# Strips one unit ahead on GpSimd, and the first PSUM copy of each chunk in two steps, in a fused involution, window attention and spectral filter kernel

## The chip, the cores and the metric

The kernel runs on one core of one Trainium2 chip. The metric is the device time of one execution in microseconds (us). Three runs of the kernel before gave 2949.04, 2952.10 and 2955.05 us; the median is 2952.1 us.

## The reference

The input x is 4 images of 128 channels and 64 by 64 pixels, float32. Two layers follow one another:

```python
x = x + involution(group_norm(x))       # a 7x7 kernel of dilation 2 per pixel and group of 16 channels
t = tokens(x)                           # 4 x 4096 tokens of 128 channels
t = t + window_attention(layer_norm(t)) # 4 heads, windows of 64, causal
t = t + sum_i weights[i] * stu(layer_norm(t)[:, :T // frac_i], ...)  # frac = 1, 2, 4, 8
x = image(t)
```

The kernel of the involution is itself computed from the pixel: `ker = w_span @ (w_reduce @ x + b_reduce) + b_span`. `stu` convolves the sequence with 16 long filters (by FFT in the reference, with the signal and with its alternating-sign twin), multiplies each of the results with a 128x128 matrix (`M_phi_plus`, `M_phi_minus`), adds them, and adds a three-tap convolution with `M_u`.

## The kernel before, in words

The program has four stages with a barrier between them. Every engine has an order of its own, written out by hand, and they meet in semaphores (`wait_ge` and `then_inc`). The change touches the first stage and the last.

**Stage 1, the involution (lines 405 to 805).** The work is cut into 16 units: 4 images, and in each the 4 parities of row and column, since a dilation of 2 never mixes parities. A unit passes through these steps:

- GpSimd writes the unit's *strips* (L535): three instructions that normalise one parity of the image from `X` into `strip[:, u % 2]`, one of two buffers. From the third unit on it waits first for `t_mm` to reach 8 (u - 1), that is, until TensorE has read the whole of the unit that used this buffer before.
- TensorE does the unit's `reduce` (L582, `psW<-strip,wrT`), which ScalarE (L659) and VectorE (L768) bring to `red`. Then `kernels` for 8 groups (L593) make the per-pixel kernels, which VectorE copies to `band` (L776).
- For 8 rows r of blocks TensorE does `windows` (transposes, L605, `psX<-weights,strip`), ScalarE copies them (L665), and `involve` (L618, `psM<-wide,win`) multiplies windows by kernels. VectorE adds the result to `X` (L786).

`unit(b, cl, another)` sets TensorE's order. While it does the windows and involutions of unit u it also makes the kernels of unit u+1: `reduce(b, cl + 1)` stands at r = 1, the eight `kernels` at r = 3 to 7, and at r = 7 the first `windows` of unit u+1. Units 0 to 11 are three passes of a hardware loop of four units (`pe.Fori`); units 12 to 15 are written out.

GpSimd has a second task in the same loop over u: the *sums*. For the last stage it combines the matrices `m_plus` and `m_minus` of filter u (L543, L547, L550, nine instructions on `mt`). They wait for the raw matrices (`raw_in`), for the store of the sums before (`mats_out`), and for `mt_max`, the maximum that VectorE takes of the sums before (L793, `largest`), which VectorE does at r = 5 of the unit. SyncE loads the raw matrices and stores the sums (L496, L498). `largest` of unit u waits for all the sums of unit u.

In GpSimd's order before, the loop body is: strips of u, sums of u.

**Stage 4, the long convolutions (lines 1477 to 1812).** The frequencies are cut into chunks, and the work runs in four groups (one for each `frac`) of 48, 24, 12 and 12 chunks. Each chunk is eight units u = 0..7:

- TensorE: `conv` (L1657) multiplies filter spectra by signal spectra into `psC[:, u % 2]`, a two-deep PSUM buffer of 1024 columns.
- ScalarE: `filtered_out` (L1748) copies it as float16 to the high half of `Y[:, s]` (s is the chunk's parity).
- VectorE: `filtered_out` (L1792) takes the remainder to the low half of `Y[:, s]`. It frees `psC` (`y_lo`).
- TensorE: `mixdown` (L1677) in eight parts of 12 matmuls multiplies `Y` by the matrices `M` into `psZ[:, s]`. Part p reads the rows 4p to 4p+3 of the 32 rows of `Y`, from all eight units of its chunk. ScalarE copies `psZ` out (L1757, `mixed_out`).

TensorE's order interleaves chunks. While it does the convs of chunk c it does the mixdown of chunk c-1: conv u is followed by part u-1. Part 7 has no conv left and stands behind conv u = 0 of the next chunk. So conv u = 0 of chunk c is followed by part 7 of chunk c-2, the last chunk that filled the same half `Y[:, s]`, then come conv u = 1 and part 0 of chunk c-1, conv u = 2 and part 1, and so on. So ScalarE's copy of u = 0 of chunk c writes the half of `Y` that part 7 still reads, and waits for it with `m_used`, which TensorE raises after every second part:

```python
act.wait_ge(c_mm, UNITS * c + u + 1)
if u == 0:
    act.wait_ge(m_used, 4 * c + 4)
```

`conv` of unit u waits until VectorE is done with the unit that used the same PSUM buffer, two units back: `pe.wait_ge(y_lo, 8 * c + u + 1)`, with `y_lo` starting at 2. The first two chunks of each group stand outside the loop; for them the wait on `m_used` is met in advance. That leaves 96 - 8 = 88 chunks in loops.

Of the kernel before, what the change touches and what calls it, by code (L numbers as in the profile page):

```python
# [10 lines left out]
ACT = mybir.ActivationFunctionType  # L11
# [40 lines left out]
NK = 16  # L52
# [38 lines left out]
def program(nc, x, w_reduce, b_reduce, w_span, b_span, w_qkv, w_proj, b_proj,  # L91
# [23 lines left out]
    with top:  # L115
# [22 lines left out]
        scales = sb("scales", [P, 3])  # L138
# [269 lines left out]
        with st1:  # L408
# [66 lines left out]
            UNITS = 4 * B  # L475
# [8 lines left out]
            with nc.Block() as block:  # L484
# [17 lines left out]
                def _(pool):  # L502
# [21 lines left out]
                    pool.wait_ge(x_in, 16 * B)  # L524
                    pool.wait_ge(gnorm, 1)

                    for u in range(UNITS):

                        b, hp, wp = u // 4, u // 2 % 2, u % 2
                        if u >= 2:  # L530
                            pool.wait_ge(t_mm, 8 * (u - 1))
                        for first, n, col, cols in ((0, 1, 3, 7), (1, 6, 0, 10), (7, 1, 0, 7)):
                            at = b * T + hp * IMG + wp + 2 * (4 * first - 3 + col)
                            src = bass.AP(X, at, [[B * T, P], [8, n], [2 * IMG, 32], [2, cols]])
                            nc.gpsimd.tensor_scalar(strip[:, u % 2, first:first + n, 3:35, col:col + cols], src, dstat[:, 2, b:b + 1],  # L535
                                                    dstat[:, 4, b:b + 1], ALU.mult, ALU.add).then_inc(strip_ready, 1)

                        pool.wait_ge(raw_in, 32 * (u + 1))
                        if u:
                            pool.wait_ge(mats_out, 16 * u)  # L540
                            pool.wait_ge(mt_max, u)
                        for q in range(2):
                            nc.gpsimd.tensor_tensor(mt[:, :, q], m_raw[:, 0], m_raw[:, 1],  # L543
                                                    ALU.subtract if q else ALU.add).then_inc(raw_used, 1)
                        pool.wait_ge(raw_used, 2 * (u + 1))
                        for e in range(NE):
                            nc.gpsimd.tensor_scalar(mt[:, e], mt[:, e], mix[:, e, u:u + 1], None, ALU.mult).then_inc(mt_step, 1)  # L547
                        for e in range(1, NE):
                            pool.wait_ge(mt_step, u * (2 * NE - 1) + NE + e - 1)
                            nc.gpsimd.tensor_tensor(mt[:, e], mt[:, e], mt[:, e - 1], ALU.add).then_inc(mt_step, 1)  # L550
# [927 lines left out]
        with st4:  # L1478
# [66 lines left out]
            with nc.Block() as block:  # L1545
# [53 lines left out]
                def _(pool):  # L1599
                    def load_matrices(g):  # L1600
                        for c in range(4):
                            if g.n:
                                pool.wait_ge(m_used, 8 + 4 * (g.chunk - 1) + c + 1)
                            cut = slice(c * NK // 2, (c + 1) * NK // 2)
                            pool.dma_start(M[:, :, cut].rearrange("p h m c -> p h (m c)"), mats16[g.set, :, :, c * (NK // 2 * P):(c + 1) * (NK // 2 * P)]).then_inc(m_in[c], 16)  # L1605

# [28 lines left out]

                @block.tensor
                def _(pe):
                    pe.sem_inc(m_used, 8)

                    def conv(g, j, s, u):  # L1640

# [19 lines left out]
                    def mixdown(g, j, s, part):  # L1661
# [8 lines left out]
                        for kq in range(4 * part, 4 * part + 4):  # L1670
# [3 lines left out]
                            for mh, yh in ((0, 0), (0, 1), (1, 0)):  # L1674
# [3 lines left out]
                                                        bass.AP(Y, first, [[8 * YP, P], [across, 2], [XS, 2], [2, XS // 2]]),  # L1678
                                                        start=(kq == 0 and not mh and not yh), stop=(kq == 2 * NK - 1 and mh == 1),
                                                        skip_group_check=True)  # L1680
                        if part % 2:
                            last.then_inc(m_used, 1)

                    def transposes(g, x):
                        if x == 0:
# [42 lines left out]
                                transposes(g, x + 1)  # L1728
                            inverse(g, x)

                def filtered(s, half, u):

                    par, wg = u % 2, u // 2
                    per = XS // 4
                    src = psC[:, par].rearrange("p (x z) -> p z x", z=2 * NK)
                    return Y[:, s, half, par, :, wg * per:(wg + 1) * per], src

                @block.scalar
                def _(act):
                    act.sem_inc(z_out, 2)  # L1740

                    def filtered_out(g, j, s, u):
                        c = g.chunk + 2 * j + s
                        act.wait_ge(c_mm, UNITS * c + u + 1)
                        if u == 0:
                            act.wait_ge(m_used, 4 * c + 4)
                        dst, src = filtered(s, 0, u)
                        nc.scalar.activation(dst, src, ACT.Copy, scale=scales[:, 0:1]).then_inc(y_hi, 1)  # L1748

                    def mixed_out(g, j, s):  # L1750
                        c = g.chunk + 2 * j + s
                        act.wait_ge(m_used, 8 + 4 * c + 4)
                        n = B * g.segs
                        src = psZ[:, s, 0:COLS].rearrange("p (o r w x) -> p o w x r", o=2, w=g.bins, r=2)
                        for po in range(2):
                            at = g.z_at + po * n * DFT_N + (2 * j + s) * (2 * g.bins)
                            last = nc.scalar.activation(bass.AP(area, at, [[20480, P], [2, g.bins], [DFT_N, n], [1, 2]]),  # L1757
                                                        src[:, po], ACT.Copy, scale=scales[:, 2:3])
                        last.then_inc(z_out, 1)
# [24 lines left out]
                def _(dve):  # L1784
                    dve.sem_inc(y_lo, 2)

                    def filtered_out(g, j, s, u):
                        c = g.chunk + 2 * j + s
                        dve.wait_ge(y_hi, UNITS * c + u + 1)
                        low, src = filtered(s, 1, u)  # L1790
                        high, _ = filtered(s, 0, u)
                        nc.vector.scalar_tensor_tensor(out=low, in0=src, scalar=scales[:, 0:1], in1=high, op0=ALU.mult,  # L1792
# [42 lines left out]
```

## Time and profile before

| what | value |
|---|---|
| median of three runs | 2952.1 us |
| the profiled execution, its own time | 2950.39 us |
| its span, first to last instruction | 2948.7 us |
| TensorE matmul busy | 2453.0 us, 83% |
| VectorE busy | 1717.4 us, 58% |
| ScalarE busy | 1418.0 us, 48% |
| GpSimd busy | 464.9 us, 16% |
| mean granted TensorE clock | 0.934 of full |
| DMA, mean over the span | 83 GB/s |

The span falls short of the execution's own time by 1.7 us, which lie around it. Stage 1's units run from about 128 us to 645 us of the span; stage 4 from about 1269 us to the end. Busy shares are means over stages: GpSimd's 16% says nothing on whether TensorE waits for it in stage 1. For that one reads who waited for whom, and then the instructions in order of time around one such wait.

In the rows, PE is TensorE's matmuls, PEld its weight loads, ACT ScalarE, DVE VectorE, POOL GpSimd, SPq SyncE's queue. An entry in brackets is the time that the engine stood idle before the instruction, and what ended that; "issue" is idle time that ended without any release that the profile shows.

### The profile page before, as it was taken

To read this page: it belongs to the slowest core of one execution; us is meant where nothing else is said; L and a number is where in the kernel's file an instruction comes from. 1 tells how busy PE (TensorE), PEld (TensorE's weight loads), DVE (VectorE), ACT (ScalarE), POOL (GpSimd) and SP (SyncE) were. 2 spreads that over 40 slices of the span, in tenths; PEclk is the share of its full clock that TensorE was granted. 3 is DMA by queue.
4 is the path that set the end of the run, shared out by engine and by line. 5 is a ranking of instruction groups with operands and counts; after the bars stand their busy time and mean duration, and the time that the engine had idled before them with its cause. 6 is when DMAs were issued, how large, how long until landed. Compare 5 with 4: busy or idle time off the path is not lost.

```text
span 2948.7 us, 79061 instructions
## 1 busy us (share of the span) xinstructions
PE 2453.0 (83%) x34045; PEld 1960.0 (66%) x34045; DVE 1717.4 (58%) x2320; ACT 1418.0 (48%) x1738; POOL 464.9 (16%) x429
## 2 busy tenths in 40 slices
PE   2277777776899589838999999999999999899898
PEld 1266656664666444327777778778788888788787
DVE  4645544567778833425666666664466664564664
ACT  1022222246676603525666665664466664564563
POOL 1433333320232008720000000000100000000000
PEclk9588888989999999959999999999999999899999
DMA  5011111103600027994333333334333334444121
GB/s 193 26 32 32 31 32 45 32 24 103 160 3 3 3 99 283 330 317 129 64 73 73 73 71 65 70 73 108 111 56 63 63 62 95 67 56 85 32 28 36
DMA packets 172841, 243.45 MB, mean 83 GB/s; under 512 B 45685, under 2 KB 109527, under 8 KB 169879
## 3 DMA queue, kind: packets, MB, share of 16 engines
q1 hardware_dynamic: 160807, 184.70, 27.7%
q0 software_dynamic: 11824, 55.58, 5.5%
q8 instruction: 177, 2.90, 0.4%
q14 instruction: 33, 0.27, 0.0%
HBM read 176.21 MB, written 105.07 MB: 95 GB/s over the span
## 4 chain that ended last, share of the span: by engine, by line
PE 45%; DVE 5%; ACT 4%; DMA 3%; SPq 1%; issue 0%; POOL 0%; DVEq 0%; POOLq 0%
PE psZ L1677 31%; PE psC L1657 11%; DVE Y L1792 4%; ACT Y L1748 4%; PE psZ L1702 3%; DMA area<-ufreq 2%; PE psT L1691 1%; DMA xo<-spill 1%; SPq L1570 0%; SPq L1567 0%; SPq L1568 0%; POOL area L1632 0%; POOL out_x L1628 0%; ACT zT L1765 0%; ACT area L1757 0%
## 5 line engine op out<-in xcount | busy, mean ns | idle before, releaser
L1792 DVE SCALAR_TENSOR_TENSOR Y<-psC,scales,Y 128x1024 f16<-128x1024 f32 x768 | 976.4, 1283 | 557.6 <-ACT Y L1748 557.6
L1677 PE MATMUL psZ<-Y,M 128*128 128x256 f16 x9216 | 1170.6, 275 | 0.0
L1748 ACT ACTIVATE Y<-psC,scales 128x1024 f16<-128x1024 f32 x768 | 844.9, 1113 | 646.9 <-PE psC L1657 452.1
L1677 PEld LDWEIGHTS psZ<-Y,M 128*128 128x128 f16 x9216 | 868.1, 96 | 149.6
L1657 PE MATMUL psC<-F,area 128*128 128x64 f16 (+2 forms) x6144 | 482.6, 223 | 152.2 <-DVE Y L1792 86.2
L1657 PEld LDWEIGHTS psC<-F,area 128*128 128x128 f16 (+1 forms) x6144 | 364.4, 99 | 220.7 <-DVE Y L1792 115.6
L665 ACT ACTIVATE win<-psX 100x1024 f32<-100x1024 f32 x128 | 131.1, 1024 | 221.6 <-PE psX L605 221.6
L1605 POOL DMA_DIRECT2D M<-mats x16 | 11.5, 720 | 1362.7 <-PE psZ L1677 1344.4
L776 DVE COPY wide<-psW 100x1024 f32<-100x1024 f32 x128 | 152.3, 1220 | 42.9 <-PE psW L593 41.6
L605 PE MATMUL psX<-weights,strip 128*100 128x128 f32 x1024 | 147.3, 291 | 24.3 <-issue 14.6
L768 DVE SCALAR_TENSOR_TENSOR red<-psW,bred_n,red 32x1024 f16<-32x1024 f32 x16 | 20.5, 1281 | 218.3 <-ACT red L659 218.3
L605 PEld LDWEIGHTS psX<-weights,strip 128*100 128x100 f32 x1024 | 118.6, 138 | 36.5 <-issue 23.1
L582 PE MATMUL psW<-strip,wrT 128*96 128x256 f32 x128 | 62.7, 646 | 87.5 <-POOL strip L535 87.5
L593 PE MATMUL psW<-red,taps 98*100 98x64 f16 x2048 | 114.1, 215 | 2.2 <-DVE red L768 0.9
L618 PEld LDWEIGHTS psM<-wide,win 100*32 100x32 f32 x8192 | 86.0, 112 | 36.4 <-issue 33.0
L618 PE MATMUL psM<-wide,win 100*32 100x32 f32 x8192 | 101.1, 201 | 10.1 <-DVE wide L776 5.7
L593 PEld LDWEIGHTS psW<-red,taps 98*100 98x100 f16 x2048 | 105.3, 130 | 6.3 <-DVE red L768 1.3
L1052 POOL TENSOR_SCALAR_AFFINE_SELECT shared<-shared 64x1024 f32<-64x1024 f32 x64 | 73.0, 1140 | 230.1 <-ACT shared L1166 228.0
L1810 DVE TENSOR_TENSOR xo<-psZ,xo 128x256 f32<-128x256 f32 x64 | 27.1, 424 | 130.9 <-PE psZ L1702 113.5
L582 PEld LDWEIGHTS psW<-strip,wrT 128*96 128x96 f32 x128 | 29.3, 244 | 109.0 <-issue 86.6
L1365 PE MATMUL psA<-XN,mu 128*128 128x512 f32 (+1 forms) x240 | 91.0, 539 | 11.0 <-DVE mu L1433 8.5
L1395 PE MATMUL psF<-shared 128*128 128x512 f32 x192 | 90.0, 603 | 11.5 <-DVE shared L1471 10.7
(222 smaller groups left out, 2377.0 us busy)
## 6 DMA issues: line engine op xcount, KB each, us to landing
area<-ufreq SPq DMA_DIRECT2D x84, 512.0 KB
ufreq<-shared SPq DMA_DIRECT2D x48, 512.0 KB, 5.6
area<-ufreq SPq DMA_DIRECT2D x168, 128.0 KB
filt_rows<-filt SPq DMA_DIRECT2D x12, 1152.0 KB
F<-filt_rows SPq DMA_DIRECT2D x48, 288.0 KB
ufreq<-ufreq POOLq DMA_DIRECT2D x1, 12288.0 KB, 58.5
X<-in_x SPq DMA_DIRECT2D x4, 2048.0 KB, 15.1
mats<-mt SPq DMA_DIRECT2D x16, 512.0 KB, 3.3
```

Of the source, the lines that this page charges most:

```text
L582: last = nc.tensor.matmul(psW[0:3 * CR, cl % 2, m * 4 * BLKS:(m + 1) * 4 * BLKS], wrT[:], src, start=True, stop=True, skip_group_check=True)
L593: last = nc.tensor.matmul(psW[0:WINP, (cl + 1 + g) % 2, at * BLKS:(at + 1) * BLKS], taps[:, g, at], red[:, cl % 2, at * BLKS:(at + 1) * BL ...
L605: last = nc.tensor.transpose(psX[0:WINP, nb * P:(nb + 1) * P], flat[:, nb, 40 * r:40 * r + WINP], ident[:])
L618: last = nc.tensor.matmul(bank[32 * ct:32 * ct + 32, :, r % 2 * 4:r % 2 * 4 + 4, nb * 4:nb * 4 + 4], win[:, r % 2, nb, 32 * ct:32 * ct + 3 ...
L665: nc.scalar.activation(win[:, r % 2].rearrange("p n c -> p (n c)"), psX[0:WINP], ACT.Copy).then_inc(t_out, 1)
L776: nc.vector.tensor_copy(band[:, cl % 2, :, g], src).then_inc(w_out, 1)
L1365: last = nc.tensor.matmul(psA[:, t % 2, c0:c1], mu[:, ne - 1, a], XN[:, b, lo:lo + 2 * (c1 - c0) - 1:2], start=(a == 0), stop=(a == AR - 1))
L1395: last = nc.tensor.matmul(psF[:, f % 2, half], fwd[:, d * P:(d + 1) * P], uT[:, p % 2, half * CH:(half + 1) * CH], start=True, stop=True)
L1657: last = nc.tensor.matmul(psC[:, par, at:at + n], U[:, w, par, b], Fs[:, w, :, 1 - par:3 - par], start=True, stop=True, skip_group_check=True)
L1677: last = nc.tensor.matmul(psZ[:, s, 0:COLS], M[:, mh, kq], bass.AP(Y, first, [[8 * YP, P], [across, 2], [XS, 2], [2, XS // 2]]), start=(kq ...
L1748: nc.scalar.activation(dst, src, ACT.Copy, scale=scales[:, 0:1]).then_inc(y_hi, 1)
L1792: nc.vector.scalar_tensor_tensor(out=low, in0=src, scalar=scales[:, 0:1], in1=high, op0=ALU.mult, op1=ALU.subtract).then_inc(y_lo, 1)
```

## The change

Two edits that have nothing to do with each other.

**GpSimd, stage 1.** The strips become a function `strips(u)`. GpSimd writes the strips of unit 0, and then in each round the strips of u+1 ahead of the sums of u. The waits and the instructions are the same; only their order on GpSimd differs.

**ScalarE, stage 4.** `KEPT` is 4, the rows of `Y` that one part of the mixdown reads. ScalarE's copy of u = 0 becomes two instructions: rows 0 to 27 when part 6 of chunk c-2 is done, and rows 28 to 31 when its part 7 is done. For this TensorE raises `m_used` after each part (16 at the start instead of 8, and all waits on it are recounted), and VectorE's wait on `y_hi` counts nine copies per chunk and stands behind both steps.

```diff
-                    for u in range(UNITS):
+                    def strips(u):
...
                             nc.gpsimd.tensor_scalar(strip[:, u % 2, first:first + n, 3:35, col:col + cols], src, dstat[:, 2, b:b + 1],
                                                     dstat[:, 4, b:b + 1], ALU.mult, ALU.add).then_inc(strip_ready, 1)
+
+                    strips(0)
+                    for u in range(UNITS):
+                        if u + 1 < UNITS:
+                            strips(u + 1)
...
-                                pool.wait_ge(m_used, 8 + 4 * (g.chunk - 1) + c + 1)
+                                pool.wait_ge(m_used, 16 + PARTS * (g.chunk - 1) + 2 * (c + 1))
...
-                    pe.sem_inc(m_used, 8)
+                    pe.sem_inc(m_used, 16)
...
-                        if part % 2:
-                            last.then_inc(m_used, 1)
+                        last.then_inc(m_used, 1)
...
-                def filtered(s, half, u):
+                def filtered(s, half, u, rows=slice(0, 2 * NK)):
...
-                    return Y[:, s, half, par, :, wg * per:(wg + 1) * per], src
+                    return Y[:, s, half, par, rows, wg * per:(wg + 1) * per], src[:, rows]
+
+                KEPT = 2 * NK // PARTS
+                STEPS_OF = [(slice(0, 2 * NK - KEPT), slice(2 * NK - KEPT, 2 * NK))] + [(slice(0, 2 * NK),)] * (UNITS - 1)
+                HI = UNITS + 1
...
-                        if u == 0:
-                            act.wait_ge(m_used, 4 * c + 4)
-                        dst, src = filtered(s, 0, u)
-                        nc.scalar.activation(dst, src, ACT.Copy, scale=scales[:, 0:1]).then_inc(y_hi, 1)
+                        for n, rows in enumerate(STEPS_OF[u]):
+                            if u == 0:
+                                act.wait_ge(m_used, PARTS * (c + 1) - 1 + n)
+                            dst, src = filtered(s, 0, u, rows)
+                            nc.scalar.activation(dst, src, ACT.Copy, scale=scales[:, 0:1]).then_inc(y_hi, 1)
...
-                        act.wait_ge(m_used, 8 + 4 * c + 4)
+                        act.wait_ge(m_used, 16 + PARTS * (c + 1))
...
-                        dve.wait_ge(y_hi, UNITS * c + u + 1)
+                        dve.wait_ge(y_hi, HI * c + u + 2)
```

GpSimd's order in stage 1, from the first strips on. `strip` are the strips (three instructions a unit), `mt` the sums. Before:

```order
L535 TENSOR_SCALAR strip<-X,dstat 128x32x7
L535 TENSOR_SCALAR strip<-X,dstat 128x6x320
L535 TENSOR_SCALAR strip<-X,dstat 128x32x7
L543 TENSOR_TENSOR mt<-m_raw 128x4x128 x2
L547 TENSOR_SCALAR mt<-mt,mix 128x256 x4
L550 TENSOR_TENSOR mt<-mt 128x256 x3
L535 TENSOR_SCALAR strip<-X,dstat 128x32x7
```

Now, from the same place:

```order
L535 TENSOR_SCALAR strip<-X,dstat 128x32x7
L535 TENSOR_SCALAR strip<-X,dstat 128x6x320
L535 TENSOR_SCALAR strip<-X,dstat 128x32x7 x2
L535 TENSOR_SCALAR strip<-X,dstat 128x6x320
L535 TENSOR_SCALAR strip<-X,dstat 128x32x7
L548 TENSOR_TENSOR mt<-m_raw 128x4x128 x2
L552 TENSOR_SCALAR mt<-mt,mix 128x256 x4
L555 TENSOR_TENSOR mt<-mt 128x256 x3
L535 TENSOR_SCALAR strip<-X,dstat 128x32x7
```

Two units' strips now stand ahead of the first sums, and from there the strips of u+1 stand between the sums of u-1 and those of u.

ScalarE's order in stage 4, from the top of a group's loop body (the first two chunks stand ahead of it). `Y<-psC` are the copies, `area<-psZ` is `mixed_out`. Before:

```order
L1748 ACTIVATE Y<-psC,scales 128x32x32
L1744 REGISTER_ALU
L1748 ACTIVATE Y<-psC,scales 128x32x32
L1752 ISA
L1757 ISA
L1757 ACTIVATE area<-psZ,scales 128x4x16x2
```

Now:

```order
L1759 ACTIVATE Y<-psC,scales 128x28x32
L1759 ACTIVATE Y<-psC,scales 128x4x32
L1754 REGISTER_ALU
L1759 ACTIVATE Y<-psC,scales 128x32x32
L1763 ISA
L1768 ISA
L1768 ACTIVATE area<-psZ,scales 128x4x16x2
```

The copy of u = 0 has become one of 28 rows and one of 4 rows of 32 columns; everything behind it keeps its order. TensorE, VectorE and SyncE issue the same instructions in the same order as before.

## Rows read from the trace of the kernel before

**Rows 1.** The page: busy us, share of the span and instructions of each engine.

```profile
PE 2453.0 (83%) x34045; PEld 1960.0 (66%) x34045; DVE 1717.4 (58%) x2320; ACT 1418.0 (48%) x1738; POOL 464.9 (16%) x429
```

**Rows 2.** Waits, 155 to 650 us: who for whom, us in total, times, longest.

```profile
PE psW L582 <- POOL strip L535: 82.6, 12, 7.3
```

**Rows 3.** Timeline around one such wait: start us, us, what [idle before].

```profile
329.44 1.06 PE L605 MATMUL psX<-weights,strip 128*100 128x128 f32 x8
333.46 2.51 POOL L543 TENSOR_TENSOR mt<-m_raw 128x512 f32<-128x512 f32 x2 [20.17 <-DVE mmax L793]
336.07 3.62 POOL L547 TENSOR_SCALAR mt<-mt,mix 128x256 f32<-128x256 f32 x4
339.77 2.32 POOL L550 TENSOR_TENSOR mt<-mt 128x256 f32<-128x256 f32 x3
342.08 3.44 POOL L535 TENSOR_SCALAR strip<-X,dstat 128x224 f32<-128x224 f32 x3
345.65 3.93 PE L582 MATMUL psW<-strip,wrT 128*96 128x256 f32 x8 [7.25 <-POOL strip L535]
363.94 1.21 DVE L793 TENSOR_REDUCE mmax<-mt 128x1024 f32 x1
```

**Rows 4.** Timeline of TensorE: one reduce that did not wait, the first and last that did.

```profile
151.36 3.86 PE L582 MATMUL psW<-strip,wrT 128*96 128x256 f32 x8
157.33 1.08 PE L605 MATMUL psX<-weights,strip 128*100 128x128 f32 x8 [0.54 <-ACT win L665]
183.16 3.93 PE L582 MATMUL psW<-strip,wrT 128*96 128x256 f32 x8 [7.25 <-POOL strip L535]
189.83 1.08 PE L605 MATMUL psX<-weights,strip 128*100 128x128 f32 x8 [0.42 <-ACT win L665]
606.28 3.93 PE L582 MATMUL psW<-strip,wrT 128*96 128x256 f32 x8 [7.29 <-POOL strip L535]
613.02 1.08 PE L605 MATMUL psX<-weights,strip 128*100 128x128 f32 x8 [0.42 <-ACT win L665]
```

**Rows 5.** Timeline: idle time of TensorE ended by "issue", and the next strips.

```profile
241.30 0.33 PE L618 MATMUL psM<-wide,win 100*32 100x32 f32 x14 [1.16 <-issue]
276.15 1.95 PE L605 MATMUL psX<-weights,strip 128*100 128x128 f32 x8 [7.01 <-issue]
276.71 3.53 POOL L535 TENSOR_SCALAR strip<-X,dstat 128x224 f32<-128x224 f32 x3
281.63 3.86 PE L582 MATMUL psW<-strip,wrT 128*96 128x256 f32 x8
```

**Rows 6.** Waits, whole span: us in total, times, longest.

```profile
ACT Y L1748 <- PE psZ L1677: 194.0, 88, 15.0
```

**Rows 7.** Timeline of stage 4 where a new chunk begins.

```profile
1412.31 0.60 PE L1657 MATMUL psC<-F,area 96*128 96x256 f16 x4
1412.75 1.53 PE L1677 MATMUL psZ<-Y,M 128*128 128x256 f16 x12
1414.32 2.12 ACT L1748 ACTIVATE Y<-psC,scales 128x1024 f16<-128x1024 f32 x2 [2.05 <-PE psZ L1677]
1415.46 2.48 DVE L1792 SCALAR_TENSOR_TENSOR Y<-psC,scales,Y 128x1024 f16<-128x1024 f32 x2 [1.88 <-ACT Y L1748]
1416.80 0.33 PEld L1657 LDWEIGHTS psC<-F,area 96*128 96x128 f16 x4 [1.01 <-DVE Y L1792]
```

**Rows 8.** Groups by shape: instructions of ScalarE, xcount, busy us, mean ns, idle before.

```profile
L1748 ACT ACTIVATE Y<-psC,scales 128x1024 f16<-128x1024 f32 x768 | 844.9, 1113 | 646.9 <-PE psC L1657 452.1 <-PE psZ L1677 194.0
L1757 ACT ACTIVATE area<-psZ,scales 128x128 f32 x176 | 55.4, 376 | 0.0
L1196 ACT ACTIVATE shared<-psG 128x512 f32<-128x512 f32 x32 | 19.1, 598 | 14.2 <-PE psG L1082 14.2
```

**Rows 9.** Windows: length, PE, PEld, DVE, ACT, POOL busy (count), granted clock, DMA.

```profile
313.40:317.20 3.80, 3.77 (x9) 2.15 (x10) 0.00 (x0) 0.00 (x0) 0.00 (x0) 0.50 0.27 79
1340.00:2040.00 700.00, 667.39 (x5854) 559.59 (x5854) 465.80 (x367) 426.06 (x458) 0.00 (x0) 1.00 0.36 71
```

## The prediction
> **What bounds the kernel now.** I read the page first: matmuls are busy for 83% of the span, GpSimd for 16%, ScalarE for 48% [rows 1]. These means cannot price either edit; what counts is whether TensorE, the busiest engine, waits for what is moved. So I read the waits next. In stage 1 TensorE's `reduce` waited 12 times for GpSimd's strips, 82.6 us in all [rows 2]. The timeline shows why: GpSimd stood idle for 20.17 us, did the sums from 333.46 us, and only then, at 342.08 us, the strips of the next unit; TensorE had been at the `reduce` since 345.65 - 7.25 = 338.40 us [rows 3]. The strips themselves had been free to start since TensorE's last `windows` of the unit that used the buffer, which ended at 329.44 + 1.06 = 330.50 us [rows 3].
>
> In stage 4 ScalarE's first copy of a chunk waited 88 times for the mixdown [rows 6], once per chunk in a loop. The timeline of one chunk shows the chain: conv u = 0 was done at 1412.31 + 0.60 = 1412.91 us, but the copy began at 1414.32, right behind part 7 (1412.75 + 1.53 = 1414.28). VectorE follows at 1415.46, and conv u = 2, which needs this PSUM buffer, at 1416.80, its weight load after 1.01 us of idling [rows 7]. Between 1340 and 2040 us TensorE's matmuls are busy 667.39 of 700 us [rows 9]; nearly all the rest is this one pause per chunk. Both edits therefore aim at time on TensorE's path.
>
> **GpSimd's order, waits.** No instruction is added or removed. The strips of u+1 can start at 330.50 us, and take 3.44 us [rows 3], so they are ready at about 334.0, 4.4 us before TensorE asks for them. The wait goes entirely, 82.6 us over 12 units. I check who is behind. The sums are queued behind the strips and their wait: they start at about 334.0 instead of 333.46 and, at 342.08 - 333.46 = 8.6 us, end at 342.6. Then comes SyncE's queue, which stores them and loads the next raw matrices, some 0.5 us later than before. VectorE's `largest`, which stands ahead of two copies of kernels, needs the sums; it came at 363.94 us [rows 3] and comes 7.25 us earlier, at 356.7, 14 us after the sums. GpSimd's work per unit, 8.6 + 3.4 = 12 us, is half of the 24.6 us that a unit takes without the wait (from 151.36 us to 183.16 - 7.25 = 175.91 us [rows 4]). So nothing of GpSimd is late next.
>
> There are 15 reduces of later units, and 12 waits. The second unit's never waited (151.36 us [rows 4]). Two stand behind the jump back of TensorE's loop: at 276.15 us it had idled 7.01 us with no releaser, the strips were written meanwhile (276.71 + 3.53 = 280.24) and `reduce` followed at 281.63 without waiting [rows 5]. These pauses are not the strips' and stay.
>
> **GpSimd's order, the clock.** Behind a 7 us wait the granted clock is 0.50, the 1.2 GHz level, for as long as `reduce` lasts [rows 9], and in some units beyond. The reduce itself hardly shows it: 3.93 us against 3.86 us where nothing waited [rows 4]. Its followers do. From the start of `reduce` to the second `windows` behind it, it is 157.33 - 151.36 = 5.97 us without a wait, and 6.67 (from 183.16) to 6.74 us (from 606.28) in the first and last of the 12 [rows 4]. The twelve excesses over 5.97, read in the same way, lie between 0.06 and 0.78 us and add up to 4.9 us. They go with the wait, since TensorE then comes from busy work. Stage 1: 82.6 + 4.9 = **87.5 us**. The bounds are 66 us (a pause of the kind of the 1.16 us at 241.30 [rows 5], plus the clock's part, left in place of each wait: 82.6 - 12 x 1.4) and 87.5 us.
>
> **ScalarE's two steps.** Step 1 copies 896 of 1024 columns. It may begin at 1412.95 us and takes at most the 1.11 us of the whole copy [rows 8], so it ends by 1414.06, before part 7 ends at 1414.28: it is hidden behind the mixdown. Step 2 copies 128 columns from PSUM and starts where the whole copy did. No row has its exact form. The nearest by size is L1757, 128 columns, 376 ns; above it, 512 columns take 598 ns [rows 8]; below it, the line through 598 ns at 512 and 1113 ns at 1024 columns gives 212 ns at 128. I take 376 ns, since it has the size, the engine and the source in PSUM. VectorE then starts 1.113 - 0.376 = 0.74 us earlier, and conv u = 2 with it, as the weight load has 1.01 us to give. 88 x 0.74 = 65.1 us. By the bounds it is 88 x (1.113 - 0.598) = 45 us to 88 x (1.113 - 0.212) = 79 us.
>
> What it costs: ScalarE gets 96 more instructions. In the loops they lie in idle time (ScalarE is busy 426 of 700 us [rows 9]). In the 8 chunks outside the loops, where no part 7 is waited for, VectorE gets its signal up to 0.26 us later (0.376 less the 0.11 us that step 1 is shorter); one start per group has TensorE waiting for that, so 4 x 0.26, some 1 us. Semaphore increments of TensorE ride on matmuls and cost nothing that I can price. Stage 4: 65.1 - 1 = **64 us**.
>
> Next in the chunk would be late: weight load of conv u = 2, still idle by 1.01 - 0.74 = 0.27 us. ScalarE's copy of u = 2 had idle time of its own before it. The loads of signal and filter for a chunk are issued a whole chunk ahead and DMA is at a share of 0.36 [rows 9]; with 14.6 us a chunk instead of 15.3 that covers them.
>
> The Trainium skill, "VectorE: DVE Perf Modes", section "The TRN2 errata", speaks against such a split: every ScalarE instruction pays a fixed cost, so many small ones are worse than a large one. Its table (172 cycles plus one per column from PSUM, at 1.2 GHz) makes step 2 an estimated 250 ns; L1757's 376 ns is above that. By the table the gain of stage 4 would be 88 x 0.86, some 76 us less 1, instead of 64.
>
> **The sum.** 87.5 + 64 = 151.5 us from the profiled execution's 2950.4 us gives **2799 us**. The median of the three runs is 2952.1, 1.7 us above the profiled one; that difference is within their spread. What a measurement of this kernel can tell from no change is about 0.2%, 6 us.
>
> **The rivals.**
>
> *A cheaper second step.* If L1757 is dear because it writes pairs of float32 at a large stride, step 2 costs nearer the line's 212 ns, and conv u = 2 comes 0.90 us earlier. That is 79 - 1 instead of 64 us, and 2785 us. For it: the two nearest shapes of larger size lie on that line. Against: 128 columns are measured at 376. The skill's table lies between, at 2788 us. 14%.
>
> *Code loading takes the place of the strips.* TensorE pauses 7.01 us at the loop's jump and 1.16 us once inside the loop, with no releaser in the trace [rows 5]. If its instruction stream was only kept up by the waits, each of the 12 leaves a pause. At 1.2 us each the time is 2799 + 14 = 2813; if the whole wait is only replaced, 2799 + 82.6 = 2882. Against it: the unit from 151.36 us to the next wait and the one from 281.63 us ran without a pause between them as long as that. "Runtime: NRT & Kernel Launch" of the Trainium skill, section "Instruction fetch mechanics", says that loading is sequential and mostly hidden, and that a taken branch out of the loaded pages stalls. The 7.01 us at the jump agree; by that rule no pause is added elsewhere. 10%, nearly all of it at the small price.
>
> *The second step is as dear as the first copy*, by its wait or by the short pieces it reads: stage 4 gives nothing, 2799 + 65 = 2864 us. 5%.
>
> *The strips do not move.* If something else held GpSimd until the sums (the t_mm count reaching it later than TensorE's record), stage 1 gives nothing: 2799 + 87.5 = 2886 us. GpSimd was idle from 313.3 to 333.46 us, so little speaks for it. 3%.
>
> *The clock falls in stage 4: slower than before.* The pause that goes is TensorE's only one per chunk. If the granted clock, 1.00 now, does not hold without it, the 88 chunks of 14.6 us, 1285 us, grow. The point where it eats all 151.5 us is 1285 / (1285 + 151.5) = 0.89 of full; at 0.85 the time would be 2799 + 227 = 3026 us. For it there is no row. Against it: over 700 us with matmuls busy for 95% the clock is 1.00 [rows 9]. 2%.
>
> **How the numbers follow.** The forecast as summed has 66%, the cheaper step 14%, code loading 10%, the dear step 5%, strips that do not move 3%, the fallen clock 2%. The range from 2780 to 2840 us takes in the forecast's bounds (2950.4 - 87.5 - 78 = 2785 at the bottom, 2950.4 - 66 - 44 = 2840 at the top), the cheaper step and the small price of code loading; about 14% lies outside. All cases but the last lie far more than 0.2% below the time before: faster 0.97, same 0.01, slower 0.02.
>
> **What would show it.** In the waits, `reduce` waiting for the strips at most once, at the start. In the timeline, GpSimd's strips ahead of the sums, `reduce` directly behind `involve`, a granted clock of 1.00 over it, 24.6 us a unit. The two pauses of 7 us at the jumps still there. In stage 4, a copy of 896 columns overlapping part 7, one of 128 columns behind it at 0.38 us, VectorE 0.03 us behind that, 14.6 us a chunk, and an idle weight load of about 0.3 us. The prediction is wrong if pauses ended by "issue" appear ahead of the reduces, if the small copy takes over 0.6 us, if conv u = 2 waits for something else, or if the clock in stage 4 falls below 1.00.

## The result, and the profile after

The changed kernel takes 2802.65 us (median of four runs, 2802.39 to 2807.84) against 2951.82 us for the kernel before (four runs, 2949.04 to 2955.05). The ratio is 0.9501, with a 95% interval from 0.9487 to 0.9515. The forecast was 2799 us with a range from 2780 to 2840: the time lies inside, 4 us above the forecast. The profiled execution has a span of 2800.6 us.

On the page, the busy time of the engines has hardly moved, as no work was taken away; only ScalarE's rose, by 33 us, as it has 96 more instructions. The span became shorter under it (busy us, share of the span, instructions; compare [rows 1]).

```profile
PE 2448.8 (87%) x34045; PEld 1951.4 (70%) x34045; DVE 1718.2 (61%) x2320; ACT 1450.9 (52%) x1834; POOL 466.6 (17%) x429
```

**Stage 1.** The waits between 124 and 600 us of the changed kernel (who for whom, us in total, times, longest). Against the 82.6 us in 12 waits of [rows 2], one wait is left, that of the very first reduce, which was there before too. GpSimd now waits for TensorE's transposes (L610, L605 before) instead of the other way round:

```profile
PE psW L587 <- POOL strip L535: 4.9, 1, 4.9
POOL strip L535 <- PE psX L610: 212.1, 14, 28.0
```

The timeline of one unit (start us, us, what, [idle before]), to be laid beside [rows 3]:

```profile
301.86 3.59 POOL L535 TENSOR_SCALAR strip<-X,dstat 128x224 f32<-128x224 f32 x3 [12.30 <-PE psX L610]
...
305.40 2.52 POOL L548 TENSOR_TENSOR mt<-m_raw 128x512 f32<-128x512 f32 x2
...
309.58 3.86 PE L587 MATMUL psW<-strip,wrT 128*96 128x256 f32 x8
...
315.55 1.08 PE L610 MATMUL psX<-weights,strip 128*100 128x128 f32 x8 [0.54 <-ACT win L670]
```

The strips are written 4.1 us ahead of the reduce, the sums follow, and the reduce has no bracket: it did not wait. From its start to the second `windows` behind it, it is now 5.97 us here too. So it is in 13 of the 15 reduces of later units. The other two, at 336.27 and 445.19 us, each follow a pause of 1.44 us that no release ended; there it is 6.34 and 6.49 us, and the granted clock over the reduce is 0.67 and 0.71. Windows of the two stages show the rest (length, PE, PEld, DVE, ACT, POOL busy with counts, granted clock, DMA). First, over the reduce and over all of stage 1, in the changed kernel:

```profile
309.60:313.40 3.80, 3.80 (x12) 1.59 (x11) 0.00 (x0) 0.40 (x1) 3.56 (x6) 1.00 0.00 0
129.50:557.90 428.40, 389.64 (x11392) 321.16 (x11393) 246.84 (x288) 147.34 (x144) 185.83 (x190) 0.96 0.14 42
```

and the whole of stage 1 in the kernel before:

```profile
128.30:645.00 516.70, 396.18 (x11392) 331.99 (x11393) 246.62 (x288) 148.11 (x144) 184.05 (x190) 0.86 0.12 35
```

Stage 1 is 516.7 - 428.4 = 88.3 us shorter. TensorE does the same 11392 matmuls in 389.64 us busy instead of 396.18, at a mean clock of 0.96 instead of 0.86. Of the 88.3 us, 82.6 us are the waits and 0.8 us the pauses without a releaser, whose five long ones are shorter (16.8 us, 17.6 before). What remains, 4.9 us, is put down to the clock; it is a remainder and not a measurement. The busy time fell by 6.5 us, part of which lay beside pauses that TensorE has anyway.

**Stage 4.** The timeline at the head of a chunk in the changed kernel, to be laid beside [rows 7]:

```profile
1338.58 1.53 PE L1682 MATMUL psZ<-Y,M 128*128 128x256 f16 x12
1338.88 1.01 ACT L1759 ACTIVATE Y<-psC,scales 128x896 f16<-128x896 f32 x1 [0.78 <-PE psC L1662]
...
1339.95 0.60 PE L1662 MATMUL psC<-F,area 96*128 96x256 f16 x4
1340.15 1.55 ACT L1759 ACTIVATE Y<-psC,scales 128x128 f16<-128x128 f32 x2 [0.27 <-PE psZ L1682]
...
1340.39 1.53 PE L1682 MATMUL psZ<-Y,M 128*128 128x256 f16 x12
1340.55 2.47 DVE L1803 SCALAR_TENSOR_TENSOR Y<-psC,scales,Y 128x1024 f16<-128x1024 f32 x2 [1.13 <-ACT Y L1759]
1341.88 0.33 PEld L1662 LDWEIGHTS psC<-F,area 96*128 96x128 f16 x4 [0.26 <-DVE Y L1803]
1341.89 0.61 PE L1662 MATMUL psC<-F,area 96*128 96x256 f16 x4
```

The matmuls of the same conv u = 2 before, one chunk ahead of [rows 7]:

```profile
1401.48 0.61 PE L1657 MATMUL psC<-F,area 96*128 96x256 f16 x4 [0.72 <-DVE Y L1792]
```

The first line is part 7 of the mixdown. Step 1 lies beside it and ended at 1339.89 us, before part 7 did (1340.11 us). The ACT row at 1340.15 us begins with step 2; the whole copy of u = 1 is merged into it. The weight load of conv u = 2 idled 0.26 us instead of 1.01, and its matmuls, which had idled 0.72 us, have no bracket any more. Conv u = 1 of this chunk and of the next start 14.57 us apart (1339.95 and 1354.52 us); before, conv u = 2 of two chunks started 15.32 us apart (1401.48 and 1416.80 us). The groups by shape of ScalarE give the sizes (xcount, busy us, mean ns, idle before), and a window the density:

```profile
L1759 ACT ACTIVATE Y<-psC,scales 128x1024 f16<-128x1024 f32 x672 | 748.4, 1114 | 379.9 <-PE psC L1662 372.1
...
L1759 ACT ACTIVATE Y<-psC,scales 128x896 f16<-128x896 f32 x96 | 96.7, 1007 | 147.8 <-PE psC L1662 147.8
```

```profile
1250.00:1950.00 700.00, 698.94 (x6080) 586.79 (x6078) 471.59 (x377) 451.81 (x520) 5.10 (x8) 1.00 0.40 80
```

Matmuls are busy in 698.94 of 700 us, against 667.39 in [rows 9]. From the first conv to the end stage 4 went from 2948.7 - 1268.8 = 1679.9 to 2800.6 - 1182.0 = 1618.6 us, 61.3 us less. What lies between the stages took 623.8 us before and 624.1 us after. The sum is closed: 88.3 + 61.3 - 0.3, less 1.25 us by which the first reduce started later (it starts between 128.0 and 129.6 us in all the profiles), are the 148.1 us between the two spans.

### The profile page after: what moved, and what is told of

The parts are those of the page before. It is cut to its first block, busy times and chain, and to the rows that moved or that the text cites. A ratio compares the mean times of both kernels' runs of the same rounds, so it can differ in the third digit from the quotient of the medians.

```text
span 2800.6 us, 79157 instructions
## 1 busy us (share of the span) xinstructions
PE 2448.8 (87%) x34045; PEld 1951.4 (70%) x34045; DVE 1718.2 (61%) x2320; ACT 1450.9 (52%) x1834; POOL 466.6 (17%) x429
## 4 chain that ended last, share of the span: by engine, by line
PE 51%; DMA 5%; SPq 1%; DVE 1%; ACT 1%; issue 0%; POOL 0%; DVEq 0%; POOLq 0%
PE psZ L1682 35%; PE psC L1662 12%; DMA area<-ufreq 4%; PE psZ L1706 3%; PE psT L1695 1%; DMA xo<-spill 1%; DVE Y L1803 1%; SPq L1575 1%; ACT Y L1759 0%; SPq L1573 0%; SPq L1572 0%; POOL area L1637 0%; POOL out_x L1633 0%; ACT zT L1776 0%; ACT area L1768 0%
## 5 line engine op out<-in xcount | busy, mean ns | idle before, releaser
L1759 ACT ACTIVATE Y<-psC,scales 128x1024 f16<-128x1024 f32 (+2 forms) x864 | 878.7, 1019 | 551.7 <-PE psC L1662 519.9
L670 ACT ACTIVATE win<-psX 100x1024 f32<-100x1024 f32 x128 | 131.0, 1023 | 217.4 <-PE psX L610 217.4
L781 DVE COPY wide<-psW 100x1024 f32<-100x1024 f32 x128 | 152.3, 1219 | 41.2 <-PE psW L598 39.4
L610 PE MATMUL psX<-weights,strip 128*100 128x128 f32 x1024 | 140.9, 282 | 22.9 <-issue 12.5
L610 PEld LDWEIGHTS psX<-weights,strip 128*100 128x100 f32 x1024 | 113.6, 133 | 35.8 <-issue 21.6
L1400 PE MATMUL psF<-shared 128*128 128x512 f32 x192 | 90.1, 603 | 11.3 <-DVE shared L1476 10.4
L535 POOL TENSOR_SCALAR strip<-X,dstat 128x224 f32<-128x224 f32 (+1 forms) x48 | 57.1, 1203 | 239.9 <-PE psX L610 212.1
L1706 PE MATMUL psZ<-inv,zT 128*128 128x256 f32 x384 | 93.3, 381 | 2.5 <-DVE xo L1821 1.4
## 6 DMA issues: line engine op xcount, KB each, us to landing
area<-ufreq SPq DMA_DIRECT2D x168, 128.0 KB
```

What stands on the lines that cost most here:

```text
L610: last = nc.tensor.transpose(psX[0:WINP, nb * P:(nb + 1) * P], flat[:, nb, 40 * r:40 * r + WINP], ident[:])
L670: nc.scalar.activation(win[:, r % 2].rearrange("p n c -> p (n c)"), psX[0:WINP], ACT.Copy).then_inc(t_out, 1)
L781: nc.vector.tensor_copy(band[:, cl % 2, :, g], src).then_inc(w_out, 1)
L1400: last = nc.tensor.matmul(psF[:, f % 2, half], fwd[:, d * P:(d + 1) * P], uT[:, p % 2, half * CH:(half + 1) * CH], start=True, stop=True)
L1706: last = nc.tensor.matmul(psZ[:, y % 2, 0:SEG], zT[:, y % 2, d * P:(d + 1) * P], inv[:, d], start=(d == 0), stop=(d == DB - 1), skip_group ...
```

## The experiments

All times stand against runs of the kernel before on the same chip; ratios are to those. Stage lengths are from the profiles: stage 1 from the first reduce to the memset that opens the next stage, stage 4 from the first conv to the end.

### Each edit alone

`strips_only` is the kernel before with GpSimd's order of the change, `steps_only` the kernel before with everything of the change in stage 4:

```diff
-                    for u in range(UNITS):
+                    def strips(u):
...
+                    strips(0)
+                    for u in range(UNITS):
+                        if u + 1 < UNITS:
+                            strips(u + 1)
```

```diff
-                        if u == 0:
-                            act.wait_ge(m_used, 4 * c + 4)
...
+                        for n, rows in enumerate(STEPS_OF[u]):
+                            if u == 0:
+                                act.wait_ge(m_used, PARTS * (c + 1) - 1 + n)
...
```

> The kernel before with GpSimd's new order alone. Theory (the two edits lie in stages that do not meet, and each gives what its own waits gave): stage 1, from the first reduce to the end, is 88.3 us shorter, as in the changed kernel (516.7 us before, 428.3 us changed), so 2951.8 - 88 = 2864 us. Rival (part of the gain needs both edits, or comes from the program's layout): more than 5 us away from 2864 us.

Measured: 2862.72 us, ratio 0.9719 (0.9697 to 0.9740). Stage 1 took 557.9 - 129.0 = 428.9 us, as in the changed kernel, and stage 4 2861.1 - 1180.9 = 1680.2 us, as in the kernel before.

> The kernel before with ScalarE's two steps alone. Theory: stage 4 is 61.3 us shorter, as in the changed kernel (1679.9 us before, 1618.6 us changed), so 2951.8 - 61 = 2891 us; stage 1 keeps its 12 waits for the strips, 82.6 us. Rival (part of the gain needs both edits): more than 5 us away from 2891 us.

Measured: 2884.84 us, ratio 0.9784 (0.9768 to 0.9801). Stage 4 took 2883.5 - 1269.1 = 1614.4 us, 65.5 less than before. Its waits in stage 1 are those of the kernel before:

```profile
PE psW L582 <- POOL strip L535: 82.5, 12, 7.3
```

The reductions add up: 2.81% and 2.16% make 4.97%, and both together gave 4.99%. `steps_only` lies 6 us below what was expected, so by the letter it meets the rival's sign (more than 5 us away). But the chip ran the kernel before 3 us faster as well, and the rival wants a gain that needs both edits, while this edit alone gained more than its share: 65.5 us in stage 4, where the changed kernel gained 61.3. The rival that needs both edits has nothing left to explain. What the two profiles also show is the spread of one: stage 1 of `steps_only`, with the code and the 82.5 us of waits of the kernel before, took 642.0 - 128.1 = 513.9 us, not 516.7.

### Is it the early start of step 1, or the split?

```diff
-                                act.wait_ge(m_used, PARTS * (c + 1) - 1 + n)
+                                act.wait_ge(m_used, PARTS * (c + 1))
```

> The changed kernel, but both steps of the copy wait for part 7. Theory (the early start of step 1 brings the gain, and the split as such costs): the second step ends about 0.90 us later than in the changed kernel, where step 1 lay under part 7, so 88 x 0.88 = 77 us more than 2802.65: 2880 us, which is 14 us slower than the whole copy in one step. Rival (two smaller copies, or the finer increments of m_used, help by themselves): below 2865 us.

Measured: 2879.68 us, ratio 0.9769 (0.9753 to 0.9786). Stage 4 took 2879.1 - 1184.7 = 1694.4 us, 14.5 us more than with the copy in one piece (1679.9) and 76 us more than with step 1 under part 7. At the head of a chunk:

```profile
1348.16 2.27 ACT L1759 ACTIVATE Y<-psC,scales 128x896 f16<-128x896 f32 x3 [2.05 <-PE psZ L1682]
1349.46 2.48 DVE L1803 SCALAR_TENSOR_TENSOR Y<-psC,scales,Y 128x1024 f16<-128x1024 f32 x2 [2.03 <-ACT Y L1759]
1350.80 0.33 PEld L1662 LDWEIGHTS psC<-F,area 96*128 96x128 f16 x4 [1.16 <-DVE Y L1803]
```

Both steps, and the copy of u = 1, now run back to back behind part 7, VectorE starts at 1349.46 instead of about 1348.6 us, and the weight load idles 1.16 us. So the gain is the overlap of step 1 with the mixdown; the split as such costs 14.5 / 88 = 0.16 us per chunk. That agrees with the timeline, where VectorE starts 1.30 us behind ScalarE instead of 1.14. The rival is out.

### What does the size of step 2 cost?

```diff
-                STEPS_OF = [(slice(0, 2 * NK - KEPT), slice(2 * NK - KEPT, 2 * NK))] + [(slice(0, 2 * NK),)] * (UNITS - 1)
+                STEPS_OF = [(slice(0, 2 * NK - 2 * KEPT), slice(2 * NK - 2 * KEPT, 2 * NK))] + [(slice(0, 2 * NK),)] * (UNITS - 1)
```

> The changed kernel with 8 rows (256 columns) in the second step instead of 4, and 24 in the first. Theory (step 2 costs by its columns, about 0.83 to 1.0 ns each, and conv u = 2 waits for its end): 0.11 to 0.13 us more per chunk, 88 x that = 9 to 11 us, 2812 to 2814 us. Rival (a fixed cost makes up the small copy, or something else holds conv u = 2): within 3 us of 2802.65.

Measured: 2807.73 us, ratio 0.9529 (0.9513 to 0.9545). In the profile stage 4 took 2801.9 - 1172.6 = 1629.3 us, 10.7 us more than the changed kernel's 1618.6. The profiled execution as a whole hides it, since its stretch between the stages was 8 us shorter. That 10.7 us is not the spread of a profile: in the five profiles with steps of 28 and 4 rows that do not wait for part 7 together, stage 4 took 1614.4 us (`steps_only`) and 1617.1 to 1619.2 us (the other four). ScalarE's groups by shape:

```profile
L1759 ACT ACTIVATE Y<-psC,scales 128x768 f16<-128x768 f32 x96 | 86.5, 901 | 147.0 <-PE psC L1662 147.0
L1759 ACT ACTIVATE Y<-psC,scales 128x256 f16<-128x256 f32 x96 | 45.5, 474 | 33.5 <-PE psZ L1682 33.5
```

In `steps_only` the small copy stands as:

```profile
L1754 ACT ACTIVATE Y<-psC,scales 128x128 f16<-128x128 f32 x96 | 35.2, 366 | 24.2 <-PE psZ L1677 24.2
```

From 366 to 474 ns it is 0.108 us per chunk, and 88 times that is 9.5 us: the size theory holds and the rival falls, but both by the stage's length. The whole time alone would not tell: 2807.73 us lies between what the two expected, and the ratios (0.9529 and 0.9501) overlap in their intervals. The five sizes of this copy lie on a line: 366, 474, 901, 1007 and 1114 ns at 128, 256, 768, 896 and 1024 columns, that is 0.83 ns per column and 260 ns for the instruction.

### Strips behind the first two sums

```diff
-                        if u + 1 < UNITS:
-                            strips(u + 1)
...
                                                     ALU.subtract if q else ALU.add).then_inc(raw_used, 1)
+                        if u + 1 < UNITS:
+                            strips(u + 1)
                         pool.wait_ge(raw_used, 2 * (u + 1))
```

> The changed kernel, but GpSimd writes the strips of u+1 behind the first two of the nine instructions of the sums of u. Theory (only the strips' readiness counts, to the microsecond): they start where the sums' scalings stood before, 2.6 us behind the sums' start, and are ready 1.2 us after TensorE reaches the reduce; in the three units in which TensorE arrives 1.4 us later, in time. 9 x 1.2 = 11 us more than 2802.65: 2814 us, with a granted clock of 1.00 over the reduce. Rival (any pause there also drops the clock): 2818 us or more, and a clock near 0.50 over the reduce.

Measured: 2825.86 us, ratio 0.9568 (0.9544 to 0.9592); the four runs were 2813.71, 2824.95, 2826.77 and 2827.70 us. The waits themselves are as the theory has them; TensorE's waits between 150 and 650 us:

```profile
PE psW L587 <- POOL strip L535: 9.8, 8, 1.3
```

Eight show, 1.2 to 1.3 us each but for one of 0.80, where nine were expected. But that is 10 us, and stage 1 became 452.3 - 428.4 = 23.9 us longer. The windows over two of the reduces, and over the stage, name most of the rest:

```profile
203.80:207.60 3.80, 3.79 (x9) 1.84 (x10) 0.00 (x0) 0.00 (x0) 3.72 (x5) 0.73 0.00 0
290.80:294.60 3.80, 3.78 (x9) 1.59 (x10) 0.00 (x0) 0.00 (x0) 3.72 (x5) 1.00 0.02 4
128.30:580.60 452.30, 400.97 (x11392) 330.96 (x11392) 247.11 (x288) 148.13 (x144) 185.19 (x189) 0.92 0.14 39
```

Both reduces follow a wait of 1.29 us. One ran at a granted clock of 0.73, the other at 1.00. Over the stage TensorE is busy 400.97 us for work that takes 389.64 in the changed kernel: 11.3 us of slow clock, as much again as the waits. (Three other profiles with the strips in the order of the changed kernel have 389.9 to 392.0 us, so this is not their spread.) Pauses without a releaser are 4.7 us more than in the changed kernel (23.1 against 18.4 us in all); why, no run shows. The three together are 25.8 us for 23.9, as some slow busy time lies beside other pauses. In its time the rival is right, and in its mechanism in part: the clock does fall behind short pauses, but not behind each, and over the reduces it was between 0.62 and 1.00 and not near 0.50. How much of the 11.3 us belongs to the waits and how much to the other pauses is not separated. Nor does it come in each execution: one of the four, at 2813.71 us, is where the theory had it, with a mean granted clock of 0.947 against 0.941 to 0.943 in the others.

### Strips behind the first six sums

```diff
-                        if u + 1 < UNITS:
-                            strips(u + 1)
...
                             nc.gpsimd.tensor_scalar(mt[:, e], mt[:, e], mix[:, e, u:u + 1], None, ALU.mult).then_inc(mt_step, 1)
+                        if u + 1 < UNITS:
+                            strips(u + 1)
```

> The changed kernel, but the strips of u+1 stand behind the first six instructions of the sums of u. Theory: ready 4.8 us after TensorE's arrival, 3.4 us in the three late units: 9 x 4.8 + 3 x 3.4 = 53 us more, 2856 us if the clock holds, up to 2861 us if it falls as behind the 7 us waits of the kernel before. The profile's granted clock over the reduce tells which.

Measured: 2859.90 us, ratio 0.9692 (0.9676 to 0.9708). TensorE waits, and the granted clock over a reduce behind such a wait and over the stage:

```profile
PE psW L587 <- POOL strip L535: 54.2, 12, 4.9
```

```profile
182.30:186.10 3.80, 3.76 (x9) 2.13 (x10) 0.00 (x0) 0.00 (x0) 2.04 (x3) 0.50 0.19 63
129.10:615.70 486.60, 398.42 (x11392) 334.67 (x11393) 246.55 (x288) 148.27 (x144) 183.47 (x190) 0.88 0.13 37
```

54.2 us of waits and 398.42 - 389.64 = 8.8 us of clock, against 58.2 us by which the stage is longer than in the changed kernel. The two make 5 us too much: part of the slow busy time lies beside TensorE's other pauses, so that busy time overstates what the clock costs. Clock and all else are 4 us on top of the waits, within the 0 to 5 us that were expected. The wait follows the strips' place in GpSimd's order to 0.1 us: 7.25, 4.85, 1.29 and 0 us with none of a unit's nine sums behind the strips, three, seven, and all nine.

### TensorE's loop written out

```diff
-                    with pe.Fori(0, B - 1, 1) as b:
+                    for b in range(B - 1):
                         for cl in range(4):
                             unit(b, cl, True)
```

> The changed kernel with TensorE's loop over the first 12 units of stage 1 written out. Theory (the pauses of 6.10 and 6.41 us ended by nothing visible belong to the jump back, TensorE fetching the code there): they go, and with them 0.95 us each of half clock behind them: 2802.65 - 14.4 = 2788 us; the three pauses of 1.44 us elsewhere may move. Rival (code comes in at a rate, and the jumps only show it): pauses of the same total appear at other places, within 3 us of 2802.65.

Measured: 2777.82 us (2775.19 to 2784.32), ratio 0.9424 (0.9408 to 0.9440): faster than the changed kernel, by more than was expected. The changed kernel's pauses that end with no releaser:

```profile
228.59 0.33 PE L623 MATMUL psM<-wide,win 100*32 100x32 f32 x14 [1.44 <-issue]
...
255.68 1.95 PE L610 MATMUL psX<-weights,strip 128*100 128x128 f32 x8 [6.10 <-issue]
...
363.71 1.95 PE L610 MATMUL psX<-weights,strip 128*100 128x128 f32 x8 [6.41 <-issue]
```

The first of them comes again at 336.00 and 444.93 us, with 1.44 and 1.45 us. With the loop written out, the whole of stage 1 and what pauses of this kind are left:

```profile
128.00:536.00 408.00, 385.30 (x11392) 317.03 (x11392) 246.82 (x288) 147.27 (x144) 185.84 (x189) 0.98 0.15 44
```

```profile
PE psM L623 <- issue: 2.6, 4, 1.1
PE psW L587 <- issue: 0.4, 1, 0.4
PE psW L598 <- issue: 0.2, 1, 0.2
```

Stage 1 took 408.3 instead of 428.4 us. The 6.10 and 6.41 us at the jumps are gone, and with them the three pauses of 1.44 us in the midst of a pass, which were not expected to go. All pauses without a releaser fell from 18.4 to 3.2 us (the longest left, 1.05 us, at another place), and busy time by 389.64 - 385.30 = 4.3 us of clock: 19.5 of the stage's 20.1 us. The ratios differ by 0.0077, some 23 us; the other 3 us lie outside stage 1, where profiles of equal code differ as much. The rival (code comes in at a rate) falls, as no pauses of the same total appeared elsewhere. The edit takes away the jump and the loop's counter together, so that TensorE fetches code in the pauses of 6 us is likely and not shown; for the three pauses in the midst of a pass, where nothing jumps, no run shows a cause.

## Why the prediction was right

**The strips' waits, 82.6 us.** All gone. The strips were ready 4.1 us ahead of the reduce instead of 4.4: they started 0.12 us behind the `windows` that they wait for (the sum had them start at once), and took 3.59 instead of 3.44 us where they now run. The sums behind them made nobody late, and `largest` never waited. `strips_mid` and `strips_later` confirm the step from the other side: the wait grows by just what stands ahead of the strips.

**The clock, 4.9 us.** Right in mechanism, and in size about right. Read as the prediction read them, the excesses over 5.97 us add up to 4.9 us before and to 0.9 us in the changed kernel, all of it in the two units behind the pauses of 1.44 us; so 4.0 us went. That the remainder of stage 1 (88.3 less 82.6 of waits and 0.8 of shorter pauses) is 4.9 us, as forecast, is luck: the same remainder between `steps_only` and `strips_only`, which differ in stage 1 by the same edit, is 513.9 - 428.9 - 82.5 - 1.6 = 0.9 us. The term lies somewhere between 1 and 5 us. It could be read off blind because one reduce of the kernel before had not waited and showed the stretch at full clock.

**Step 2, 376 ns.** It took 366 to 367. Of the three prices offered, L1757's row was right, and the line through 512 and 1024 columns (212 ns) was wrong, because its two points are of different instructions. The trace shows in what they differ. The copies of `psC` and L1757 read `scales` beside the tile that they copy, and L1196 reads nothing beside it [rows 8]. Two more rows of the kernel before:

```profile
L1424 ACT ACTIVATE shared<-psF 128x1024 f16<-128x1024 f32 x48 | 49.1, 1023 | 50.3 <-PE psF L1395 38.4 <-DMA ufreq<-shared 11.8
L659 ACT ACTIVATE red<-psW,bred_n 96x1024 f16<-96x1024 f32 x16 | 17.7, 1109 | 149.1 <-PE psW L582 149.1
```

With such a second operand (`scales`, `bred_n`) 1024 columns took 1109 to 1114 ns, without one 1023, although L1424 writes float16 too; so the type is not what parts them. No run varied the operand alone, and L303, which has none and writes float16 numbers that do not lie side by side, took 598 ns for 384 columns, so it is not all that adds. The prediction took L1757 for its size, its engine and its source. That this row also has the operand was not among its reasons, and so the right price was partly luck. The rival of a cheaper step falls with the line. The table of the Trainium skill, "VectorE: DVE Perf Modes", section "The TRN2 errata", gave an estimate of 250 ns; the measurement decides. The table's slope, a column per cycle of 1.2 GHz, agrees with the 0.83 ns of `eight_rows`; its fixed part does not, being 172 cycles, an estimated 143 ns, against 260 ns in the rows.

**Step 1 hidden, chunk of 14.6 us, 0.27 us left.** Step 1 began at 1338.88, 0.13 us behind the conv instead of 0.04, and ended 0.26 us before step 2 could start. The chunk is 14.57 us long and the weight load idles 0.26 us. That was read off nearly to the last digit, because the timeline of one chunk had all of the chain in it. One reading was too generous: that the weight load had 1.01 us to give. What a chunk could give is told by the matmuls. From the start of part 7 to the conv behind it, which does not wait, it is 1.37 us (1338.58 to 1339.95); from part 0 to conv u = 2 it was 1416.80 - 1414.55 = 2.25 us before. So 0.88 us was to be had, not 1.01. The forecast took 0.74 and is not touched by it; the rival of a cheaper step, at 0.90, was.

**Stage 4, 64 us.** 61.3 us in the changed kernel's profile, 65.5 in that of `steps_only`, and 60.7 to 62.8 in the three others with the same steps. The forecast lies inside, 1 to 3 us above four of the five. The difference of 4 us for the same stage shows how far a single profile carries.

**Code loading.** The pauses without a releaser were thought to stay as they were. They did, about: 6.10 and 6.41 us instead of 7.01 and 7.25, and three of 1.44 us instead of 1.16, 0.96 and 1.18. The rival's cheap form, a pause left in place of each wait, did not come.

**The clock in stage 4** held 1.00 with matmuls busy for 99.8% of 700 us, so the rival on the other side had no ground. What remains between 2799 and 2802.65 us is the missing 3 us of stage 4 and a first reduce 1.25 us later, less what stage 1 gave beyond the forecast.

**Left open.** VectorE could take the first 28 rows of u = 0 before step 2. By the idle weight load that looks like 0.26 us more per chunk, but matmuls are busy already in 698.94 of 700 us, and from part 0 to conv u = 2 it is now 1341.89 - 1340.39 = 1.50 us against 1.37 where no conv waits: 0.13 us a chunk, an estimated 11 us in all. It was not tried. Why the granted clock falls behind one pause of 1.3 us and not behind the next is not settled either.

## What to carry to other kernels

Order the work of a lightly loaded engine by who waits for it: GpSimd was busy for 16% of the span and yet held TensorE for 83 us, because a job nobody was waiting for stood ahead of one that TensorE needed. Where a copy waits for the last reader of its target, let the part that is already free go first and keep the remainder small; the gain is the overlap, and the split alone costs. When the price of an instruction is taken from another one's row, compare all of its operands, not only its size. Price a pause of TensorE at its length and its clock together, and look for pauses with no releaser at the jumps of its loops. Take a few profiles of the same code before a term of a few us is called confirmed.

## What the runs showed of the hardware

- **Waits of 1.3 us went with as much again in slow clock.** In `strips_mid` 9.8 us of waits went with 11.3 us more busy time for the same matmuls, while 54.2 us of waits in `strips_later` went with 8.8 us. Behind the long ones the granted clock was 0.50 over the reduce, which hardly slows (3.93 against 3.86 us); behind the short ones it was between 0.62 and 1.00 there. The low clock was also found in places where the matmuls do feel it, behind pauses that are no waits; how much of the 11.3 us each kind cost is not shown. One instance in `strips_mid`, behind a pause of 1.35 us with no releaser: eight transposes in 1.93 us at a granted clock of 0.50, where they take 1.06 us at full clock:

```profile
471.01 0.37 PE L623 MATMUL psM<-wide,win 100*32 100x32 f32 x18 [1.35 <-issue]
471.32 2.62 PE L598 MATMUL psW<-red,taps 98*100 98x64 f16 x32
473.75 1.93 PE L610 MATMUL psX<-weights,strip 128*100 128x128 f32 x8
```

- **At each jump back of TensorE's loop over four units there was a pause of 6 to 7 us, and in each pass another of 1.0 to 1.4 us at one place in its midst.** These are the figures before and after (7.01 and 7.25, 6.10 and 6.41; 0.96 to 1.18, 1.44 and 1.45). Written out, both kinds went.
- **The reduce hardly feels the clock.** Its 8 matmuls of 256 float32 columns took 3.93 us at a granted clock of 0.50 and 3.86 us at 1.00, where eight transposes of 128 columns nearly halve (1.95 us at 0.50, behind the jump, and 1.06 us). What else limits it, no run here shows.
- **GpSimd's strips took 3.59 us beside a busy VectorE and 3.44 us beside an idle one;** VectorE's copies kept their 1219 to 1220 ns. TensorE and ScalarE were busy in the first case and idle in the second too, so which of them slows GpSimd is not shown.
- **ScalarE's copies from PSUM that read a second operand took some 90 ns longer.** 1109 to 1114 ns with `scales` or `bred_n`, 1023 ns without, at 1024 columns.
